# Output projection in 2x2 block products with seven sub-products, summed over four parts of the heads

**Profile.** How to read it: one execution, slowest core, us unless ns; L and a number is a source line. 1 busy time by engine, 2 the same in 40 slices (tenths; PEclk the granted TensorE clock), 3 DMA queues, 4 the chain that set the end, 5 groups by cost and what they waited for, 6 DMA issues and landing times. The chain is left out here.

```text
span 3465.7 us, 52933 instructions
## 1 busy us (share of the span) xinstructions
PE 3354.8 (97%) x18238; PEld 2987.4 (86%) x18238; DVE 2278.8 (66%) x3850; ACT 1590.3 (46%) x3336; POOL 1035.4 (30%) x1220
## 2 busy tenths in 40 slices
PE   8999999899999999999999899999979999999998
PEld 7888888899999899999999778778769999977777
DVE  6555576776766577777777523333247998967776
ACT  5333344443433577777777422322256666621120
POOL 0000000000000577777777110000012545446544
PEclk9999999999999999999999999999989999999999
DMA  4333323454444433344433654554336887799888
GB/s 150 106 98 100 104 95 98 114 141 126 111 119 110 129 108 97 112 115 112 113 91 89 193 122 120 165 151 121 110 119 213 284 285 276 281 327 334 285 294 309
DMA packets 490438, 556.80 MB, mean 161 GB/s; under 512 B 174292, under 2 KB 370388, under 8 KB 490228
## 3 DMA queue, kind: packets, MB, share of 16 engines
q1 hardware_dynamic: 438308, 368.12, 35.8%
q0 software_dynamic: 50848, 183.92, 15.3%
q10 hardware_dynamic: 1072, 2.10, 0.2%
HBM read 440.86 MB, written 113.18 MB: 160 GB/s over the span
## 5 line engine op out<-in xcount | busy, mean ns | idle before, releaser
L2374 PE MATMUL wo_acc<-wo_w,wo_l 128*128 128x512 f32 (+1 forms) x2496 | 576.5, 393 | 17.6 <-DVE wo_l L2324 17.4
L2374 PEld LDWEIGHTS wo_acc<-wo_w,wo_l 128*128 128x128 f32 (+1 forms) x2496 | 461.7, 185 | 132.2 <-DVE wo_w L2348 17.0
L322 PE MATMUL kv_bank<-kv_wo,operands 128*128 128x512 f32 x2016 | 476.4, 392 | 2.5 <-ACT kv_scratch L434 2.5
L842 PE MATMUL pr_bank<-pr_xo,operands 128*128 128x400 f32 x2304 | 431.4, 347 | 13.2 <-DVE pr_out L969 7.6
L322 PEld LDWEIGHTS kv_bank<-kv_wo,operands 128*128 128x128 f32 x2016 | 374.7, 188 | 78.7 <-issue 2.9
L842 PEld LDWEIGHTS pr_bank<-pr_xo,operands 128*128 128x128 f32 x2304 | 421.6, 189 | 16.0 <-issue 13.2
L1909 PE MATMUL hid_acc<-x1t,hid_w 128*128 128x304 f32 x2688 | 401.5, 306 | 11.7 <-DVE hid_w L2025 11.7
L1909 PEld LDWEIGHTS hid_acc<-x1t,hid_w 128*128 128x128 f32 x2688 | 383.3, 191 | 14.4 <-DVE hid_w L2025 5.7
L2649 PE MATMUL w_acc<-w_w,w_l 128*128 128x512 f32 (+1 forms) x1680 | 385.3, 392 | 7.6 <-DVE w_l L2598 5.5
L2649 PEld LDWEIGHTS w_acc<-w_w,w_l 128*128 128x128 f32 (+1 forms) x1680 | 307.8, 183 | 84.7 <-DVE w_l L2598 5.5
L2324 DVE TENSOR_TENSOR wo_l<-wo_l_raw,wo_l 128x512 fp32r<-128x512 f32 (+1 forms) x208 | 139.3, 672 | 345.1 <-ACT wo_l L2297 345.1
(11 more groups left out here) (242 smaller groups left out, 5332.1 us busy)
## 6 DMA issues: line engine op xcount, KB each, us to landing
wo_l_raw<-o_scratch SPq DMA_DIRECT2D x192, 256.0 KB, 2.9
pair_raw<-in_L_xattn_Wq_dram SPq DMA_DIRECT2D x64, 512.0 KB, 5.8
q_scratch<-pr_out SPq DMA_DIRECT2D x128, 200.0 KB, 2.5
o_scratch<-o_stage SPq DMA_DIRECT2D x64, 400.0 KB, 3.5
q_raw<-q_scratch SPq DMA_DIRECT2D x64, 384.0 KB, 3.1
stage<-in_ctx_dram SPq DMA_DIRECT2D x45, 512.0 KB, 3.8
h_scratch<-c_raw SPq DMA_DIRECT2D x28, 608.0 KB, 6.6
wo_w_raw<-in_L_xattn_Wo_dram SPq DMA_DIRECT2D x16, 1024.0 KB, 7.2
```

The lines of the kernel that those rows point to most:

```text
L322: last = pe.matmul(bank[:, BANK[i], :], so[:, i, a, c, :], wo[i][:, e, c, :], start=(not opened and c == 0 and (a, e) == PAIRS[0]), stop=( ...
L842: last = pe.matmul(bank[:, BANK[i], :width], wo[:, i, a, c, :], xo[i][:, e, c, :], start=(not opened and c == 0 and (a, e) == PAIRS[0]), s ...
L2374: last = pe.matmul(acc[p][:rows, :], l[j % 2][:, a, k, :rows], w[:, c, m * per + k, :], start=(m == 0 and k == 0 and (a, c) == PAIRS[0]), ...
```

**Timings so far.**

| what | before |
|---|---|
| median of 3 runs | 3465.1 us (3463.26 to 3466.41) |
| the profiled execution's own time | 3467.63 us |
| its span in the profile | 3465.7 us |
| TensorE busy | 3354.8 us (97% of the span) |
| VectorE, ScalarE, GpSimd busy | 2278.8, 1590.3, 1035.4 us |
| memory read and written | 440.86 MB and 113.18 MB |
| first and last matmul of the output projection start | 1931.7 us, 2519.7 us |

**Task.**

```python
h = concatenate([ctx, layernorm(x)], axis=1)          # ctx: 16 x 361 x 1024
q = layernorm(x) @ Wq                                 # 32 heads of 128
k, v = h @ Wk, h @ Wv                                 # 4 heads of 128, each for 8 query heads
attn = softmax(q k^T / sqrt(128))
x = x + (attn v).reshape(16, 100, 4096) @ Wo          # the output projection
xf = layernorm(x)
idx = argmax over each block of 64 of (xf @ c1.T @ c2.T)   # 56 blocks
x = x + relu(w1[idx] . xf) @ w2t[idx]
```

**Modification.** The output projection is taken in four parts of eight heads. Within a part, a unit is a pair of token tiles (256 tokens x 1,024 columns), whose 2x2 blocks are formed from seven sub-products of four heads x 128 tokens x 512 columns; the sums of weight blocks are formed once for each part, the sums of operand blocks and of results for each pair, all on VectorE. The last 64 tokens form a unit with four sub-products, and the very first pair takes eight plain ones. `x` is copied into `x1` by one transfer during the query stage; the first three parts add their results to `x1` by accumulating transfers that GpSimd issues, and the last part loads the sum, adds its own result, takes the statistics and stores. Four accumulators for each of two units take all eight banks. The weights of a part are replaced slot by slot while the last unit of the part before and the first of the new one run. Buffers that were separate (`keep`, `c1_raw`, `c2_raw`, part of the ring of the projection down) lie in the space of the raw weights afterwards.

```diff
         def _(pool):
             pool.memset(moments[:, :, :], 0.0).then_inc(cleared, 1)
+            pool.wait_ge(w_low, 14)
+            pool.dma_start(x1, x).then_inc(x1_started, 16)
...
-            for p in range(2):
-                act.wait_ge(source_stored[p], 16 * NT)
+            for k in range(4):
+                act.wait_ge(source_stored[k], 16 * wo_stores(k, WO_UNITS * WO_PARTS))
...
-def project_out(nc, sem, name, left, first_stored, left_stored, weights, residual, out, w_raw, l_raw, w_landed,
-                l_landed, stored, beside, stats, ahead):
...
+def wo_stores(k, u):
+    part, x = divmod(u, WO_UNITS)
+    return WO_STORES[k] * part + (x if k < 2 or x < 2 else x - 1)
...
+def project_out(nc, sem, left, left_stored, rows, weights, out, xa, raw0, x_landed, raw_landed, x1_started, stored,
+                beside, stats, ahead):
...
+    heads, _, tokens = left.shape
+    per = heads // WO_PARTS
+    half, cols = per // 2, 512
+    NU = WO_PARTS * WO_UNITS
+    tail = tokens % (2 * P)
+    lone = (tokens - tail) // P
+    assert tokens == 2 * P * (WO_UNITS - 1) + tail and tail <= P and weights.shape == (heads * P, 2 * cols)
+    RING = 5
...
+    n_ops = [4 if u == 0 else 2 if is_tail(u) else 7 for u in range(NU)]
+    n_products = [8 if u == 0 else 4 if is_tail(u) else 7 for u in range(NU)]
+    op0 = [sum(n_ops[:u]) for u in range(NU)]
...
+    PLAIN_A = (0, 3, 1, 4)
+    PLAIN_B = (0, 3, 2, 6)
+    PLAIN = ((0, 0, A), (1, 0, C), (0, 1, B), (1, 1, D), (2, 2, A), (3, 2, C), (2, 3, B), (3, 3, D))
...
+    TAIL_PLAIN = ((0, 0, A), (0, 3, B), (1, 6, B), (1, 2, A))
...
+    REFILL = ((0, 4), (1, 2), (3, 0), (2, 2), (4, 1), (5, 3), (6, 0))
+    REFILL_AT = {0: 0, 1: 1, 3: 2, 5: 3, 7: 4, 8: 5, 10: 6}
...
+        o = sb("out", [P, 4, cols])
+        w = sb("w", [P, 7, 2, half, cols], F32R)
+        l = sb("l", [P, RING, 2, half, P], F32R)
+        raw = [raw0[:, :, :], sb("raw1", [P, per, 2 * P])[:, :, :]]
+        sf = sb("sf", [P, 2, half, P])
...
+        def acc(u, b, n=P):
+            return bank[:n, 4 * (u % 2) + b, :]
...
+        def source(n):
+            u, i = ops[n]
+            r = raw[u % 2]
+            if is_tail(u):
+                return r[:, i * half:(i + 1) * half, :tail]
+            a11, a12 = r[:, :half, :P], r[:, half:, :P]
+            a21, a22 = r[:, :half, P:], r[:, half:, P:]
+            if u == 0:
+                return (a11, a21, a12, a22)[i]
+            return (a11, sf[:, 1], a12, sf[:, 0], a21, a22, sf[:, 1])[i]
...
+            def load_partial(u, k):
+                sp.wait_ge(stored[k], 16 * wo_stores(k, u))
+                before = [count_at[e] for e in count_events if e[0] < u and e[1] == k]
+                if before:
+                    sp.wait_ge(counted, before[-1])
+                sp.dma_start(o[:height(u), k, :], at_tile(u, k)).then_inc(partial[k], 16)
...
+                    if x == 2 and i == 2 and not last_part:
+                        if part:
+                            sp.wait_ge(w_low, refilled(part, 6))
+                        else:
+                            sp.wait_ge(w_low, T3_LOW)
+                        load_w(1, part + 1, 0, 0)
+                        load_w(0, part + 1, 0, 1)
+                        load_w(2, part + 1, 1, 1)
+                        load_w(3, part + 1, 1, 0)
+                        load_w(4, part + 1, 0, 0)
+                    if x == WO_UNITS - 1 and i == 2 and not last_part:
+                        sp.wait_ge(w_low, refilled(part + 1, 1))
+                        load_w(2, part + 1, 1, 0)
+                    if x == WO_UNITS - 1 and i == 4 and not last_part:
+                        sp.wait_ge(w_low, refilled(part + 1, 2))
+                        load_w(0, part + 1, 1, 1)
...
+            def send(u, k):
+                filled(pool, u, TILE_OF[k])
+                if where(u)[0] < WO_PARTS - 1:
+                    pool.dma_start(at_tile(u, k), o[:height(u), k, :], accum_op=ALU.add).then_inc(stored[k], 16)
+                else:
+                    pool.dma_start(at_tile(u, k), o[:height(u), k, :]).then_inc(stored[k], 16)
...
+            pool.wait_ge(x1_started, 16)
+            for u in range(NU):
+                if u == 0:
+                    order = (0, 2, 1, 3)
+                elif is_tail(u):
+                    order = (1, 0)
+                else:
+                    order = (0, 3, 2, 1)
+                for k in order:
...
+            def part_product(u, n, slot, b, opens, closes=True, again=False):
+                for c in range(half):
+                    for a, e in PAIRS:
+                        last = pe.matmul(acc(u, b, height(u)), operand(n, a)[:, c, :], w[:, slot, e, c, :],
+                                         start=(opens and c == 0 and (a, e) == PAIRS[0]),
+                                         stop=(closes and c == half - 1 and (a, e) == PAIRS[-1]),
+                                         skip_group_check=again)
+                last.then_inc(prod, 1)
...
+            for u in range(2, NU):
+                part, x = where(u)
+                last_part = part == WO_PARTS - 1
+                if is_tail(u):
+                    for m, (y, slot, b) in enumerate(TAIL_PLAIN):
+                        pe.wait_ge(l_low, op0[u] + y + 1)
+                        if m < 2:
+                            wait_bank(u, b)
+                        if m == 3:
+                            pe.wait_ge(by_act, act_at[u, "s1"])
+                        part_product(u, op0[u] + y, slot, b, m < 2, m != 1, m == 3)
+                    continue
+                for i in range(7):
+                    pe.wait_ge(l_low, op0[u] + i + 1)
+                    if u == 2 and i in (1, 3, 4, 5):
+                        pe.wait_ge(w_low, {1: T2_LOW, 3: T1_LOW, 4: T3_LOW, 5: T4_LOW}[i])
+                    if x == 0:
+                        pe.wait_ge(w_low, refilled(part, SLOT_AT[i]))
+                    if i in (0, 1, 3, 5):
+                        wait_bank(u, BANK[i])
+                    if i == 2:
+                        pe.wait_ge(by_act, act_at[u, "s1"])
+                    if i == 4:
+                        pe.wait_ge(by_dve, dve_at[u, "u2"])
+                    if i == 6:
+                        pe.wait_ge(by_dve, dve_at[u, "c22a" if last_part else "c22"])
+                    part_product(u, op0[u] + i, i, BANK[i], i not in (2, 4, 6), True, i in (2, 4, 6))
...
+            def high_t(n):
+                act.wait_ge(t_made, n + 1)
+                if n == 0:
+                    act.wait_ge(prod, done(1, 1))
+                act.activation(w[:, SLOT_OF_T[n], 0], X[(0, 2, 3, 1)[n]], ACT.Copy).then_inc(w_high, 1)
...
+            def high_w(part, k):
+                slot, x = REFILL[k]
+                act.wait_ge(prod, done(WO_UNITS * part - 1, slot))
+                if slot in (0, 2, 6):
+                    act.wait_ge(x_landed[x], landed_at(x, part, second=True))
+                else:
+                    act.wait_ge(t_made, 4 * part + SLOT_OF_T.index(slot) + 1)
+                act.activation(w[:, slot, 0], X[x], ACT.Copy).then_inc(w_high, 1)
...
+            def hold(u):
+                if is_tail(u - 1):
+                    if u - 1 > 1:
+                        act.wait_ge(by_dve, dve_at[u - 1, "c12"])
+                else:
+                    act.wait_ge(by_dve, dve_at[u - 1, "c21"])
+                act.activation(s1[:height(u), :], acc(u, A, height(u)), ACT.Copy).then_inc(by_act, 1)
...
+            act.wait_ge(prod, done(1, 2))
+            take(1, "c12", 1, B)
+            high(9)
+            act.wait_ge(prod, done(1, 3))
+            take(1, "c11", 0, A)
+            high_t(3)
+            high(10)
+            for u in range(2, NU):
+                part, x = where(u)
...
+                for i in range(n_products[u]):
+                    act.wait_ge(prod, done(u, i))
+                    if i == 0:
+                        hold(u)
+                    if i == (3 if is_tail(u) else 2) and not last_part:
+                        take(u, "c11", 0, A)
+                    for n in prepared[product0[u] + i]:
+                        high(n)
+                    to, k = refill_at(u, i)
+                    if k is not None:
+                        high_w(to, k)
...
+            def low_w(slot, x, count):
+                dve.wait_ge(w_high, count)
+                dve.tensor_tensor(w[:, slot, 1], X[x], w[:, slot, 0].bitcast(F32), ALU.subtract).then_inc(w_low, 1)
...
+                to, a, b = ((0, 0, 1), (2, 2, 0), (3, 3, 2), (1, 2, 1))[n]
+                dve.tensor_tensor(X[to], X[a], X[b], ALU.subtract).then_inc(t_made, 1)
...
+            def sum_left(u, n):
+                r = raw[u % 2]
...
+                    last = dve.tensor_tensor(sf[:, 0], a21, a22, ALU.add)
+                elif n == 1:
...
+                    last = dve.tensor_tensor(a21, a11, a21, ALU.subtract)
...
+                    last = dve.tensor_tensor(sf[:, 1], a12, sf[:, 1], ALU.subtract)
...
```

(211 more changed lines are left out.)

347 lines of the change are left out of this document (209 added, 138 removed).

**Forecast.** TensorE was taken to bound the output projection: 588 us, with 63.8 us of matmuls removed, becomes 513 + 12 idle = 525 us, 63 less; with a little more at the norm handover, 3465.1 - 64 = 3401 us, range 3389 to 3424 us.

**After the run.** Run time went down by 1.2%.

| what | before | after |
|---|---|---|
| median of 4 runs | 3464.18 us | 3425.92 us (3421.36 to 3426.68) |
| ratio to before, 95% interval | | 0.9879 [0.9867, 0.9891], 42 us |
| span of the profiled execution | 3465.7 us | 3419.2 us |
| matmuls of the output projection | 2,496, busy 576.5 us | 2,220, busy 516.4 us |
| TensorE's idle time ahead of them | 17.6 us | 30.8 us |

The kernel is 38 us faster by the medians, 42 by the ratio; the forecast was 64. These are TensorE's groups of instructions by line in the changed kernel, with the columns of the earlier trace rows; the output projection is now two lines, L2472 and, for the very first pair, L2484.

The account below looks back on a forecast made before the run.

Parts of the forecast that it names:

- 276 matmuls fewer at 0.231 us, 63.8 us, all on the path: Output projection: matmuls fall from 2,496 to 2,220, worth 63.8 us on the path that sets the end.
- 12 us of idle time in the stage: Output projection: TensorE idles 12 us in place of 17.6, about 4 at the start and 2 to 3 per part change.
- a pair in the last part wants 16 us of VectorE against 19.4 us of TensorE: Output projection, last part: some 24 VectorE passes, 16 us, fit tightly beside 84 matmuls, 19.4 us.
- the conversions of weights, staggered over products: Output projection, part changes: weight conversions spread over products no longer stand in the way; 2 to 3 us idle per change.
- A wait of about 4 us at the start of the stage: Start of the output projection: TensorE idles about 4 us, part of the 12 us of idle time.
- The key and value stage, with no idle time in 395 us, as the model: Key and value stage: already works with seven sub-products and no idle time in 395 us.
- The base of the sum, a stage of 588 us before the change: Output projection before the change: runs from 1931.7 to 2519.9 us, 588 us, to become 525 us, 63 less.
- The strongest way to a slower kernel, accumulating transfers that hold the queue for 8 us each: Output projection stores: 78 transfers would take 624 us, ending the program near 3,630 us; chance of slower 0.04.

**Why the direction was right and the size was not.**

The forecast gain was 64 us, the measured one 42 us. The main cause of the measured gain is the fall from 2,496 to 2,220 matmuls in a stage that TensorE bounds. With 276 matmuls put back in the changed kernel and everything else left as changed, the time rose by 58.6 us (ratio to the kernel before 1.0048 in place of 0.9879) and was then 17 us above the kernel before.

- **276 matmuls fewer at 0.231 us, 63.8 us, all on the path: right.** TensorE's busy time for the output projection fell by 60.1 us. The 3.7 us that lack are clock: 0.2326 us for a matmul in the changed kernel, from lower granted clocks around its long waits; with the three longest waits inside the stage all but gone it was 0.2293 us.
- **12 us of idle time in the stage: wrong, and this is the step that failed.** It was 30.8 us. The forecast argued by sums: a pair in the last part wants 16 us of VectorE against 19.4 us of TensorE, so it fits, and the conversions of weights, staggered over products, are out of the way. The load did fit: VectorE was busy for 334.8 of the 485 us from 1985 to 2470 us. But VectorE worked through its instructions in order, as its timeline shows, and in the first three parts the two sums behind the fifth product stood behind a pass over 2,048 columns of weights, 2.29 us long. For these sums, of 0.69 us each, there was one product of slack, the sixth, 12 matmuls or 2.8 us. That gave six waits of 1.0 us and, with two such passes and operands between them, three of 3.45 us at the changes of parts. With three of these passes per part placed one product later, and not one of them less, the idle time inside the stage fell from 21.3 to 6.9 us and the time by 21 us. This is what the missing 22 us mostly were.
- **A wait of about 4 us at the start of the stage: it was 9.5 us.** The load of the first attention output, issued behind 4 MB of weights, took 16.3 us to land. Issued ahead of them (in a kernel that also had the passes on VectorE moved and the copy of `x` in pieces) it landed in 7.6 us and the wait was 5.5 us.
- **The key and value stage, with no idle time in 395 us, as the model: a poor one in this respect.** It forms its sums of weight blocks once, in its first 50 us; the output projection has to form and convert seven blocks anew for each part, in the middle of the stage.
- **The base of the sum, a stage of 588 us before the change: slightly wrong.** 588 us counts from the first matmul, while the 12 us of idle time held the wait before it. With that wait in both, the stage went from 594 to 547 us, where 594 to 525 would have been forecast: 69 us. The shortfall is 18.8 us of idle time and 3.7 us of clock.
- **The copy of `x` into `x1`: left out of the sum.** It cost 6.6 us of idle time in the query stage, by delaying one block of query weights. Moved whole to the key and value stage, it cost 6.9 us there; cut into 16 pieces of 400 KB in that stage, nothing that the rows show. The Trainium skill, "DMA: Bandwidth & Descriptors", section "Issuing engines are not separate DMA queues", states that transfers run on the same 16 engines and interleave, whichever engine issued them. The trace agrees that two issuers share the engines: the copy was issued by GpSimd and the delayed load by SyncE, and the load, 26.7 us long, had landed only when the copy's 25.6 us were over.
- **The strongest way to a slower kernel, accumulating transfers that hold the queue for 8 us each: it did not come.** They landed in 4.8 us at the median (71 stores of 256 KB in the first three parts). With plain stores in their place, which leave the adding out, these landed in 2.6 us, the ratio was 0.9897 [0.9881, 0.9914] and the idle time inside the stage 21.2 us, as with the accumulating ones.

With the three causes taken away together (the passes moved, the copy in pieces, the first load ahead of the weights) the kernel took 73 us less than the kernel before, and the idle time of the stage was 13.1 us, near the 12 us of the forecast.

By the medians the time, 3425.9 us, lies just past the upper edge of the range given, 3424 us; by the ratio, 0.9879 of the 3465.1 us that the forecast counted from, it is 3423 us. That it came so near is in part luck. The slip in the base made the forecast gain some 5 us too small. And up to the last matmul of the output projection the profiled execution had gained 39 us, but its span 46.5 us: the other 7.5 us fell in the stages behind, in small waits that moved either way, and this execution was the fastest of the four. What caused them is not settled. The wait of 2.83 us in the last part, behind which VectorE had waited 5.15 us for a load of partial sums, was not tried.

**What to carry to other kernels.**

That an engine's work fits into another's time by sum says little: look, product by product, at what stands in its queue ahead of the one result that the bounding engine waits for next, and put long passes for later work behind that result, not before it. A large transfer that nobody waits for can still delay a small one that somebody does; send it in pieces, and issue what is needed first ahead of what is needed later. To learn what a restructured stage costs by itself, put back the work that it saved: here the 17 us of cost stood out at once, some 9.6 us as idle time of the stage and 7.7 us as idle time of the query stage, where the copy ran.

**What the runs showed of the hardware.**

Some waits of TensorE cost more than their length, because the granted clock is lower around them. Windows of the changed kernel around the wait of 3.44 us that ends at 2210.4 us, and one with a wait of 1.0 us (columns: stretch, length, busy of PE, PEld, DVE, ACT, POOL, granted clock as a share of full speed, DMA share, GB/s):

```profile
2203.00:2213.00 10.00, 6.56 (x24) 5.07 (x23) 8.56 (x12) 5.49 (x5) 1.73 (x2) 0.81 0.65 213
2213.00:2223.00 10.00, 10.00 (x39) 8.10 (x38) 5.21 (x5) 4.90 (x6) 0.87 (x1) 0.85 0.54 90
2223.00:2233.00 10.00, 9.29 (x42) 7.35 (x40) 8.70 (x10) 4.74 (x6) 0.87 (x1) 1.00 0.68 189
```

```profile
2003.00:2023.00 20.00, 19.00 (x85) 15.40 (x84) 13.12 (x18) 5.08 (x10) 3.45 (x4) 1.00 0.80 203
```

In the ten microseconds that hold the wait of 3.44 us, and in the ten behind them, the mean of the granted clock is 0.81 and 0.85, so for part of them TensorE ran at the lower of its two levels, 1.2 and not 2.4 GHz; around the wait of 1.0 us it stayed at 1.00. The 84 matmuls behind the three longest waits inside the stage took 20.74, 21.92 and 20.89 us, the 84 behind a wait of 1.0 us 19.32 us. In the ten microseconds behind the wait of 2.83 us in the last part the granted clock was 0.83 too. Placing three passes of VectorE per part one product later took away 14.4 us of TensorE's waits, and 7.3 us of its busy time went with them.

An accumulating store of 256 KB into memory landed in 4.8 us at the median; plain stores of the same size in the same places of the program landed in 2.6 us.

A copy of 6.4 MB within memory, issued by GpSimd as one transfer, held up a load of 512 KB that SyncE had issued at about the same time: 26.7 us to landing, against 6.2 us for the quickest load of its kind nearby. In the key and value stage one such transfer cost 6.9 us of TensorE's time; as 16 transfers of 400 KB in that stage the same copy added no idle time.
